# A scratch tensor's layout and the number of its loads: attention and FFN kernel on one Trainium2 core

## The chip, the core and the metric

The kernel runs on one NeuronCore of one Trainium2 chip. The metric is device time in microseconds (us) of one execution; three executions were timed. Of the engines, PE is TensorE (matmul), DVE is VectorE, ACT is ScalarE, POOL is GpSimd, and SP is SyncE, whose queue issues every DMA of this kernel. The profile shows one of the three timed executions.

## The reference, cut to what matters

The input `x` has 8 sequences of 2048 tokens of 256 features. A gated delta rule (a linear attention with a 16 x 16 state for each of 16 heads) is followed by two layer norms and a gated FFN:

```python
x_act = tanh(x);  static_out = x_act @ W.T      # q = k = x_act by heads, v = static_out by heads
for t:                                          # for each of 8 sequences x 16 heads
    S = lam * S
    u = beta * (v_t - S^T k_t)
    S = S + k_t u^T;  o_t = S^T q_t
y = static_out + o
x = layernorm(x + layernorm(y) * gamma + beta_ln)
x = layernorm(x + (silu(x @ wg.T) * (x @ wu.T)) @ wd.T)
```

## The kernel before

The recurrence over tokens is done in chunks of C = 16 tokens. 128 partitions hold 8 sequences (B) x 16 tokens, and one step of the main loop handles NW = 4 such chunks, so there are NS = 32 steps of T = 64 tokens. In each chunk the rule becomes: multiply the keys by the state, subtract that from the values, multiply by the inverse of a unit triangular 16 x 16 matrix, and update the state. The four chunks of a step follow one another (w = 0 to 3), each with three rounds of 32 small matmuls into PSUM bank `pc`, with DVE and ACT work between them. That is the serial recurrence.

The triangular matrix comes from products of keys with keys (the "gram" matrices): for each sequence b, head h and chunk n, a 16 x 16 matrix over tokens i and j. PE makes it with partitions (b, i) and free axes (h, j, n), in `gs`. To invert all matrices at once DVE wants partitions (b, h) and free axes (i, j, n), in `gh`. This exchange of h and i goes through DRAM: `sp_store_gram` writes `gs` to the scratch tensor `scr_g`, and `sp_load_gram` reads it back as `gh`. Both are 512 KB a step. DVE then masks `gh` (L410), ACT copies it to `tt` (L649), and DVE eliminates (L426, L431) to get the inverse, which goes through another scratch tensor, `scr_t`, into the block-diagonal stationary tile `tb`.

The program is a software pipeline written out by hand. In step s, while the recurrence of step s runs, the engines also prepare step s+1 (gram matrices, inverse, static output), load, take tanh of and transpose the keys of step s+2, and finish the norms and the FFN of steps s-1 and s-2. Each engine has one function (`pe_step`, `dve_step`, `act_step`, `pool_step`, `sp_step`) that fixes its order, and works strictly in that order. They meet at semaphores: `n_of(name, q)` is the count that semaphore `name` has when step q is done, and `PER` says by how much each grows in a step; a DMA adds 16.

SP's order in a step is: two stores of the transposed keys to `scr_x` (L929), eight loads of `xb` (L947) and eight of `e` (L938), one for each sequence; four loads of the residual (L992); two stores of the inverse to `scr_t` (L969) and, when these have landed, eight loads of `tb` for chunks 0 and 1 (L977); eight copies of scaled keys into `kb` (L986); the gram store (L955); eight loads of `tb` for chunks 2 and 3 (L977); the gram load (L962); four loads of the next `x` into `xa` (L920); four stores of finished output (L1000); and eight copies into the other half of `kb` (L986). That is 66 DMAs.

Two consumers matter besides the gram matrices. ACT's tanh (L606) waits for the `xa` loads and stands in ACT's order ahead of the update of chunk 2. ACT's copy of the static output (L635) writes into the tile from which the output stores of the same step read, so it waits until these four stores have landed:

```python
            if g == 0:
                act.wait_ge(SEM["res"], n_of("res", q - 2))
                act.wait_ge(SEM["out"], n_of("out", q - 3))
```

Here q is s+1, so `q - 3` is the output that step s stores. PE's transposes of the keys of step s+2 wait for that copy, DVE's `xt` (L390) for the transposes, and SP's first store of the next step (wait at L924) for `xt`.

Of the kernel before, what the change touches and what calls it, by code (L numbers as in the profile page):

```python
# [5 lines left out]
F32 = mybir.dt.float32  # L6
# [7 lines left out]
B, L, D = 8, 2048, 256  # L14
H, DH = 16, 16
C = P // B
NW = 4
T = NW * C
# [17 lines left out]
def build(nc, x, W, ln_gamma, ln_beta, eta, lam_logit, w_gate, w_up, w_down, out):  # L36
# [8 lines left out]
    with ctx:  # L45
        def sb(name, shape, dt=F32):
            return ctx.enter_context(nc.sbuf_tensor(name, shape, dt))

        def sem(name):
            return ctx.enter_context(nc.semaphore(name))  # L50
# [27 lines left out]
        gh = sb("gh", [P, C, C, NW])  # L78
# [42 lines left out]
        pd = ctx.enter_context(nc.psum_tensor("pd", [P, 512], F32))  # L121

        scr_x = nc.dram_tensor("scr_x", [2, 2, P, B, T], F16).ap()
        scr_g = nc.dram_tensor("scr_g", [C, B, H, T], F32).ap()
        scr_t = nc.dram_tensor("scr_t", [B, 2, H, C, T], F16).ap()

        PER = dict(
            xin=64, xa=1, xtp=2, xth=2, xt=2,
            sq=1, nr=1, nb=1, k16h=2, k16=2,
            xtd=32, e=128, xb=128, vp=2, v=2,  # L130
            gp=4, ga=4, g=4, gd=16, gh=16,
            tf=29, tc=1, t1=1,
            t16h=2, t16=2, td0=16, td1=16, tb0=128, tb1=128, kb0=128, kb1=128,
            kp=4, r1=4, r0=4, rh=4, r=4,
# [8 lines left out]
        SEM = {name: sem("s_" + name) for name in PER}  # L143
# [8 lines left out]
        def n_of(name, q, k=None):  # L152

            k = PER[name] if k is None else k
            if k <= 0:
                q, k = q - 1, k + PER[name]
            return q * PER[name] + k if q >= 0 else 0
# [792 lines left out]
        def sp_store_gram(sp, q, p):  # L950
            sp.wait_ge(SEM["g"], n_of("g", q))
            sp.sem_inc(s_hop, 1)
            sp.wait_ge(SEM["gh"], n_of("gh", q - 1))

            sp.dma_start(scr_g.rearrange("i b h t -> b i (h t)"),  # L955
                         gs[:, :, :, :].rearrange("p h j n -> p (h j n)")).then_inc(SEM["gd"], 16)

        def sp_load_gram(sp, q, p):
            sp.wait_ge(SEM["gd"], n_of("gd", q))
            sp.sem_inc(s_hop, 1)  # L960
            sp.wait_ge(SEM["tf"], n_of("tf", q - 1))
            sp.dma_start(gh[:, :, :, :].rearrange("p i j n -> p i (j n)"),  # L962
                         scr_g.rearrange("i b h t -> (b h) i t")).then_inc(SEM["gh"], 16)

        def sp_store_inverse(sp, q, p, g):
            sp.wait_ge(SEM["t16"], n_of("t16", q, g + 1))
# [35 lines left out]
        def sp_step(sp, s, p):  # L1002
            if live(s + 1):
                sp_store_keys(sp, s + 1, 1 - p, 0)
                sp_store_keys(sp, s + 1, 1 - p, 1)
                sp_spread_packed_keys(sp, s + 1, 1 - p)
                sp_spread_keys(sp, s + 1, 1 - p)
            if live(s - 1):
                sp_load_residual(sp, s - 1, 1 - p)
            if live(s):  # L1010
                sp_store_inverse(sp, s, p, 0)
                sp_store_inverse(sp, s, p, 1)
                sp_load_inverse(sp, s, p, 0)
                sp_load_kb(sp, s, p, 1)
            if live(s + 1):
                sp_store_gram(sp, s + 1, 1 - p)
            if live(s):
                sp_load_inverse(sp, s, p, 1)
            if live(s + 1):
                sp_load_gram(sp, s + 1, 1 - p)  # L1020
            if live(s + 2):
                sp_load_x(sp, s + 2, p)
            if live(s - 2):
                sp_store_out(sp, s - 2, p)
            if live(s + 1):
                sp_load_kb(sp, s + 1, 1 - p, 0)
# [178 lines left out]
```

## Time and profile before

| | us |
|---|---|
| three executions | 1822.38, 1826.87, 1828.82 |
| median | 1826.87 |
| the profiled execution | 1828.82 |
| its span in the trace | 1827.0 |
| outside the span | 1.8 |

No engine is busy all the time: the page gives DVE 78%, PE 76%, ACT 60% and POOL 43% of the span. Issuing DMAs is not counted as busy, so SP has no row there; it is seen in the chain of waits, where its queue is written SPq, and in the timeline. The rows of the trace that matter stand in groups further down. In a timeline row, the first number is the start from the span's beginning, the second the time from the first instruction's start to the last one's end, then engine, line, operation, tiles and count; brackets give the idle time before it and what ended it.

### The profile page before, as it was taken

The page shows a single profiled execution, that of the slowest core. Times are in us where ns is not written, and L with a number is a line of the kernel's source. Part 1 is how long each engine was busy: PE and PEld are TensorE (multiplying, and loading weights), DVE is VectorE, ACT ScalarE, POOL GpSimd, SP SyncE. Part 2 cuts the span into 40 slices and gives each one's busy share as a digit, 9 for nine tenths or more (in the row PEclk, how much of TensorE's full clock was granted, in tenths as well). Part 3 has the DMA queues.
Part 4 walks back from the last instruction along what each step waited for, and adds up shares of the span by engine and source line. Part 5 has one row for each costly group of instructions (what it writes and reads, how often), then busy time and mean ns, then how long its engine had stood idle before and what let it go on. Part 6 is the DMA issues. An engine that isn't in the chain of part 4 may idle for free.

```text
span 1827.0 us, 53670 instructions
## 1 busy us (share of the span) xinstructions
PE 1387.4 (76%) x21032; PEld 1075.2 (59%) x21032; DVE 1423.6 (78%) x3479; ACT 1099.6 (60%) x2339; POOL 784.0 (43%) x1106
## 2 busy tenths in 40 slices
PE   1254888788888878887888788788888878888764
PEld 0244666666666656666666566666666666666542
DVE  8267888888888888887888888787888887878741
ACT  0233666666756666666666666676666666766544
POOL 6012444445444444454444444444434435444442
PEclk9855888888998888889898888898988888988877
DMA  2455555555555455555655565455445665454200
GB/s 69 82 105 112 98 110 121 116 109 116 114 117 108 105 119 121 107 117 114 114 110 106 113 122 109 110 116 113 104 107 118 124 106 116 113 112 97 67 24 24
DMA packets 700541, 190.98 MB, mean 105 GB/s; under 512 B 620160, under 2 KB 687744, under 8 KB 700288
## 3 DMA queue, kind: packets, MB, share of 16 engines
q1 hardware_dynamic: 700288, 187.55, 49.7%
q8 instruction: 165, 2.70, 0.7%
q14 instruction: 88, 0.72, 0.1%
HBM read 103.55 MB, written 67.11 MB: 93 GB/s over the span
## 4 chain that ended last, share of the span: by engine, by line
SPq 30%; PE 22%; DMA 19%; DVE 13%; issue 8%; ACT 7%; POOL 1%; ACTq 0%; POOLq 0%; DVEq 0%
PE pc L175 9%; SPq L977 8%; DMA scr_t<-t 6%; SPq L938 6%; SPq L947 6%; SPq L986 5%; DMA scr_x<-xt 3%; PE pd L272 3%; SPq L992 3%; DMA scr_g<-gs 2%; PE pf L220 2%; PE pu L246 2%; DMA y_out<-v 2%; PE pf L209 2%; DMA xa<-L_attn_x 2%
## 5 line engine op out<-in xcount | busy, mean ns | idle before, releaser
L879 POOL TENSOR_TENSOR hlo<-gate,hhi 128x512 f16<-128x512 f32 x192 | 228.7, 1193 | 327.9 <-ACT hhi L710 327.5
L175 PE MATMUL pc<-R,tb 128*128 128x32 f16 x4096 | 158.1, 189 | 158.9 <-DVE R L362 139.3
L175 PEld LDWEIGHTS pc<-R,tb 128*128 128x128 f16 x4096 | 147.2, 118 | 178.3 <-DVE R L362 154.0
L175 PE MATMUL pc<-S,e 128*128 128x32 f16 x4096 | 157.1, 186 | 66.9 <-DVE S L383 66.8
L175 PEld LDWEIGHTS pc<-S,e 128*128 128x128 f16 x4096 | 151.6, 118 | 84.2 <-DVE S L383 77.0
L209 PEld LDWEIGHTS pf<-xb,e 128*128 128x128 f16 x4096 | 152.4, 118 | 64.7 <-DMA e<-scr_x 47.6
L209 PE MATMUL pf<-xb,e 128*128 128x32 f16 x4096 | 156.2, 191 | 41.3 <-DMA e<-scr_x 39.9
L272 PE MATMUL pd<-wd_t,hhi 128*128 128x256 f16 x768 | 175.4, 275 | 13.9 <-DVE xr L481 8.5
L175 PEld LDWEIGHTS pc<-U,kb 128*128 128x128 f16 x4096 | 154.0, 118 | 52.8 <-DVE U L370 50.6
L175 PE MATMUL pc<-U,kb 128*128 128x32 f16 x4096 | 159.8, 190 | 26.4 <-DVE U L370 26.4
L272 PE MATMUL pd<-wd_t,hlo 128*128 128x256 f16 x768 | 175.1, 275 | 0.0
L246 PE MATMUL pu<-x1hi,wu_t 128*128 128x512 f16 x384 | 156.2, 407 | 19.5 <-DVE x1lo L468 12.6
L431 DVE TENSOR_TENSOR tt<-tt,gs 128x56 f32<-128x56 f32 (+6 forms) x448 | 157.8, 352 | 15.4
L475 DVE SCALAR_TENSOR_TENSOR gate<-pu,gate 128x512 f32<-128x512 f32 x192 | 130.7, 681 | 49.1 <-ACT gate L704 29.8
L220 PE MATMUL pf<-w_t,xt 128*128 128x256 f16 x1024 | 162.7, 313 | 0.3 <-DVE gs L416 0.3
L840 POOL TENSOR_TENSOR bu<-U 128x256 f32<-128x256 f16 x128 | 88.2, 689 | 172.2 <-DVE U L370 171.8
L597 ACT ACTIVATE S<-Sp 128x256 f16<-128x256 f32 x128 | 53.3, 416 | 170.6 <-DVE Sp L376 170.2
L426 DVE TENSOR_TENSOR gs<-tt,gh 128x56 f32<-128x56 f32 (+6 forms) x448 | 144.9, 323 | 13.4 <-ACT tt L649 1.1
L246 PE MATMUL pu<-x1lo,wu_t 128*128 128x512 f16 x384 | 154.2, 401 | 0.0
L246 PE MATMUL pg<-x1hi,wg_t 128*128 128x512 f16 x384 | 147.6, 384 | 1.6 <-ACT gate L704 1.3
L246 PE MATMUL pg<-x1lo,wg_t 128*128 128x512 f16 x384 | 146.6, 382 | 0.0
L704 ACT ACTIVATE gate<-pg 128x512 f32<-128x512 f32 x192 | 114.0, 594 | 52.3 <-POOL hlo L879 37.4
(118 smaller groups left out, 3280.1 us busy)
## 6 DMA issues: line engine op xcount, KB each, us to landing
xa<-L_attn_x SPq DMA_DIRECT2D x128, 128.0 KB
scr_x<-xt SPq DMA_DIRECT2D x64, 256.0 KB, 2.1
xb<-scr_x SPq DMA_DIRECT2D x256, 64.0 KB, 2.9
e<-scr_x SPq DMA_DIRECT2D x256, 64.0 KB, 3.7
scr_g<-gs SPq DMA_DIRECT2D x32, 512.0 KB
gh<-scr_g SPq DMA_DIRECT2D x32, 512.0 KB, 4.0
kb<-k SPq DMA_DIRECT2D x512, 32.0 KB, 2.3
scr_t<-t SPq DMA_DIRECT2D x64, 256.0 KB
```

The source lines that it names most:

```text
L175: last = pe.matmul(pc2[:, :, cols], stationary(h, a), moving[:, :, cols], start=a == 0, stop=a == 1)
L209: last = pe.matmul(pf[n % 2][:, 2 * h * C:2 * (h + 1) * C].rearrange("p (z j) -> p z j", z=2), E[p][:, ez, h, :, :, n].rearrange("p b i -> ...
L220: last = pe.matmul(pf[g][:, (n % 2) * D:(n % 2 + 1) * D], xt[:, half, xz, :, :, n].rearrange("p b i -> p (b i)"), w_t[:, half, wz, :], sta ...
L246: last = pe.matmul(bank[:, :], wt[:, half, t * P:(t + 1) * P], xp[:, half, :], start=half + part == 0, stop=half + part == 2)
L272: last = pe.matmul(pd[:, (n % 2) * D:(n % 2 + 1) * D], hp[:, t, n * P:(n + 1) * P], wd_t[:, t, :], start=n % 2 + t + part == 0, stop=n % 2 ...
L426: dve.tensor_tensor(tmp[:, m, 0:C - 1 - j, :], tt[:, m, j:j + 1, :].to_broadcast([P, j, C - 1 - j, NW]), gh[:, i, j, :][:, None].to_broadc ...
L431: dve.tensor_tensor(tt[:, m, i, :], tt[:, m, i, :], tmp[:, m, 0:C - 1 - j, :], ALU.add)\
L475: dve.scalar_tensor_tensor(gate[:, k, :], pu[k][:, :], W_SCALE * HS / XS, gate[:, k, :], ALU.mult, ALU.mult).then_inc(SEM["h"], 1)
L704: act.activation(gate[:, k, :], pg[k][:, :], ACT.Silu, scale=W_SCALE / XS).then_inc(SEM["si"], 1)
L879: pool.tensor_tensor(hlo[:, t, :], gate[:, t % 2, :], hhi[:, t, :], ALU.subtract).then_inc(SEM["hl"], 1)
L938: sp.dma_start(E[p][DH * b:DH * (b + 1), :, :, b].rearrange("k z h i n -> k (z h) (i n)"), src[:, :, b, :]).then_inc(SEM["e"], 16)
L977: sp.dma_start(tb[C * b:C * (b + 1), g, :, b].rearrange("j h i z m -> j h (i z m)"), scr_t[b, g].rearrange("h j t -> j h t")).then_inc(SEM ...
```

## The change

The scratch tensor `scr_g` changes its axes from (i, b, h, t) to (b, i, h, t). The store is written with the partition as one axis of 128, `(b i)`, where it had been 8 sequences by 16 tokens. The load is cut into eight, one for each sequence, each filling 16 partitions of `gh`, and the semaphore `gh` therefore grows by 128 in a step where it grew by 16. The bytes moved, the size of a contiguous piece (4 KB in the store, 256 bytes in the load) and every wait are the same.

```diff
-        scr_g = nc.dram_tensor("scr_g", [C, B, H, T], F32).ap()
+        scr_g = nc.dram_tensor("scr_g", [B, C, H, T], F32).ap()
...
-            gp=4, ga=4, g=4, gd=16, gh=16,
+            gp=4, ga=4, g=4, gd=16, gh=128,
...
             sp.wait_ge(SEM["gh"], n_of("gh", q - 1))
-
-            sp.dma_start(scr_g.rearrange("i b h t -> b i (h t)"),
+            sp.dma_start(scr_g.rearrange("b i h t -> (b i) (h t)"),
                          gs[:, :, :, :].rearrange("p h j n -> p (h j n)")).then_inc(SEM["gd"], 16)
 
         def sp_load_gram(sp, q, p):
             sp.wait_ge(SEM["gd"], n_of("gd", q))
             sp.sem_inc(s_hop, 1)
             sp.wait_ge(SEM["tf"], n_of("tf", q - 1))
-            sp.dma_start(gh[:, :, :, :].rearrange("p i j n -> p i (j n)"),
-                         scr_g.rearrange("i b h t -> (b h) i t")).then_inc(SEM["gh"], 16)
+            for b in range(B):
+                sp.dma_start(gh[H * b:H * (b + 1), :, :, :].rearrange("h i j n -> h i (j n)"),
+                             scr_g[b].rearrange("i h t -> h i t")).then_inc(SEM["gh"], 16)
```

SP's queue in one full step of the kernel before, from the stores of the inverse to the first store of the next step; each row is a line, the tiles, the shape as the DMA instruction carries it, and how many follow each other:

```order
L969 DMA scr_t<-t 8x16x1024 x2
L977 DMA tb<-scr_t 16x16x64 x8
L986 DMA kb<-k 16x16x64 x8
L955 DMA scr_g<-gs 8x16x1024
L977 DMA tb<-scr_t 16x16x64 x8
L962 DMA gh<-scr_g 128x16x64
L920 DMA xa<-L_attn_x 128x1x256 x4
L1000 DMA y_out<-v 8x16x256 x4
L986 DMA kb<-k 16x16x64 x8
L929 DMA scr_x<-xt 128x2x512 x2
```

The same place of SP's queue in the changed kernel:

```order
L969 DMA scr_t<-t 8x16x1024 x2
L977 DMA tb<-scr_t 16x16x64 x8
L986 DMA kb<-k 16x16x64 x8
L954 DMA scr_g<-gs 128x1024
L977 DMA tb<-scr_t 16x16x64 x8
L962 DMA gh<-scr_g 16x16x64 x8
L920 DMA xa<-L_attn_x 128x1x256 x4
L1000 DMA y_out<-v 8x16x256 x4
L986 DMA kb<-k 16x16x64 x8
L929 DMA scr_x<-xt 128x2x512 x2
```

Nothing changes its place. The gram store has the shape 128x1024 in place of 8x16x1024, and seven more DMAs stand between the loads of `tb` and those of `xa`. The orders of PE, DVE, ACT and POOL are the same in both kernels.

## Rows read from the trace of the kernel before

**Rows 1.** The page: busy time of the engines, and the chain by engine.
```profile
PE 1387.4 (76%) x21032; PEld 1075.2 (59%) x21032; DVE 1423.6 (78%) x3479; ACT 1099.6 (60%) x2339; POOL 784.0 (43%) x1106
...
SPq 30%; PE 22%; DMA 19%; DVE 13%; issue 8%; ACT 7%; POOL 1%; ACTq 0%; POOLq 0%; DVEq 0%
```

**Rows 2.** Waits of SP's queue: total us, times, longest us.
```profile
SPq L974 <- DMA scr_t<-t: 110.4, 32, 4.5
SPq L924 <- DVE xt L390: 67.4, 45, 7.4
...
SPq L1000 <- ACT v L690: 15.4, 36, 0.7
...
SPq L960 <- DMA scr_g<-gs: 6.1, 3, 5.4
SPq L920 <- DVE nb L402: 5.9, 12, 0.8
```

**Rows 3.** Timeline of SP's queue over one step.
```profile
1092.12 3.92 SPq L977 DMA_DIRECT2D tb<-scr_t  x8
...
1102.77 0.64 SPq L955 DMA_DIRECT2D scr_g<-gs  x1
1103.53 5.88 SPq L977 DMA_DIRECT2D tb<-scr_t  x8
1109.53 0.38 SPq L962 DMA_DIRECT2D gh<-scr_g  x1
1110.11 2.96 SPq L920 DMA_DIRECT2D xa<-L_attn_x  x4
1113.18 2.91 SPq L1000 DMA_DIRECT2D y_out<-v  x4
1116.21 5.32 SPq L986 DMA_DIRECT2D kb<-k  x8
1124.09 2.36 SPq L929 DMA_DIRECT2D scr_x<-xt  x2
...
1132.34 4.12 SPq L938 DMA_DIRECT2D e<-scr_x  x8
```

**Rows 4.** Timeline of SP, second and third load behind the gram store.
```profile
1103.94 1.85 SPq L977 DMA_DIRECT2D tb<-scr_t  x1
1105.85 1.10 SPq L977 DMA_DIRECT2D tb<-scr_t  x1
```

**Rows 5.** Issues by line: duration in ns, min/median/max; first and last start.
```profile
L929 SPq DMA_DIRECT2D scr_x<-xt x64: 360/386/1812, 52.3 to 1649.5; - x64
...
L955 SPq DMA_DIRECT2D scr_g<-gs x32: 627/634/1647, 74.3 to 1679.3; - x32
L962 SPq DMA_DIRECT2D gh<-scr_g x32: 376/377/1612, 80.4 to 1687.9; - x32
```

**Rows 6.** The page's DMA issues: KB each, median us from issue to landing.
```profile
scr_x<-xt SPq DMA_DIRECT2D x64, 256.0 KB, 2.1
xb<-scr_x SPq DMA_DIRECT2D x256, 64.0 KB, 2.9
...
gh<-scr_g SPq DMA_DIRECT2D x32, 512.0 KB, 4.0
...
tb<-scr_t SPq DMA_DIRECT2D x512, 32.0 KB, 2.1
```

**Rows 7.** Waits of the compute engines: total us, times, longest us.
```profile
ACT xa L606 <- DMA xa<-L_attn_x: 44.4, 13, 35.0
...
DVE gh L410 <- DMA gh<-scr_g: 14.2, 11, 6.6
...
ACT v L635 <- DMA y_out<-v: 8.4, 17, 0.8
```

**Rows 8.** The chain of waits, output stores of two neighbouring steps: start, us.
```profile
1012.12 4.12 DMA y_out<-v
...
1063.62 5.12 DMA y_out<-v
```

## The prediction, made before the changed kernel ran

> **What bounds the kernel now.** I read the page first. No compute engine is near full: DVE 78%, PE 76% [rows 1]. The chain that ended last is spent by 30% in SP's queue and by 19% in DMAs [rows 1], so the question is how full SP is. SP's timeline answers that: over the 31.6 us from 1092.12 to the start of the key store at 1124.09, the queue issues almost without a gap [rows 3]. The only idle piece is between the end of the `kb` copies (1116.21 + 5.32 = 1121.53) and 1124.09, 2.6 us. Then I read SP's own waits [rows 2]. It waits 110.4 / 32 = 3.45 us a step for the two stores of the inverse to land, which nothing hides, and 67.4 / 32 = 2.1 us a step for `xt`. Apart from that `xt` wait SP has no slack. The first to the last gram load lie 80.4 to 1687.9 apart [rows 5], which is 31 steps of 51.9 us. PE and DVE are each busy about 44 us of a step (1387.4 / 32 and 1423.6 / 32). So SP's queue and the serial recurrence bound the step together, each waiting for the other at a few points.
>
> The points at which the engines wait for what SP issues behind the gram store are three [rows 7]. DVE's mask waits for `gh` 11 times; without the first, 6.6 us, that is 7.6 us in 10 steps. ACT's tanh waits for `xa` 13 times; without the first, 35.0 us, it is 9.4 us in 12 steps. ACT's copy of the static output waits for the output stores to land 17 times, 8.4 us in all, and these landings stand in the chain of waits with 4.12 and 5.12 us [rows 8]. More than half the steps have one of the last two at its limit.
>
> **The change part by part.** Three prices, all on SP's queue.
>
> *Seven more issues.* The gram load is now one issue of 0.38 us [rows 5]. Eight loads with the same shape, 16x16x64, take 3.92 us as a group where nothing obstructs them (the loads of `tb` at 1092.12), and the eight `e` loads, with twice the rows each, take 4.12 us [rows 3]. I take 4.0, so this adds 4.0 - 0.4 = +3.6 us between the start of the first gram load and that of `xa`. Bounds +3.5 and +3.75. It lies on the queue in full, since SP is idle nowhere before the `xa` and `y_out` issues.
>
> *The store's own issue.* The gram store takes 0.63 us to issue, the key store, whose outer axis is 128, takes 0.39 [rows 5]. The new form has outer axis 128: -0.25 us, bounds 0 and -0.25.
>
> *What the store does to the issues behind it.* This is the larger item, and it is easy to miss. The same eight `tb` loads take 3.92 us ahead of the gram store and 5.88 us behind it [rows 3]. The second takes 1.85 us and the third 1.10 [rows 4], and the third ends at 1106.95, which is 4.2 us after the store began to issue. The queue is held until the store has gone far enough, and that costs 1.96 us. What would a store of outer axis 128 do? From below: the key store moves 256 KB in that form and lands in 2.1 us [rows 6], so 512 KB lands between 2.1 and 4.2 us after its issue. The third `tb` load would end unhindered about 0.4 + 0.1 + 3 x 0.48 = 1.9 us after the store's start. So the lift is at most the whole 1.96 us and at least nothing (4.2 stays 4.2). I take -1.8, near the full value, for this reason: the gram load, 512 KB with outer axis 128, is followed by four `xa` issues that take 2.96 us, where the four output stores behind them take 2.91 [rows 3]. A 128-row transfer of the same bytes thus hardly holds back what follows.
>
> The Trainium skill, page "DMA: Bandwidth & Descriptors", section "Why a DMA increments its semaphore by 16 and not by 1", says that a DMA runs on the largest number of engines, up to 16, that divides the slowest axis of both sides; by that the store went over 8 engines and now goes over 16. By that rule the drain of 4.2 us would become 2.1, and the sum below would stay as it is, within 0.2 us a step. The 4.2 us against 2.1 for half the bytes do not contradict it and do not prove it.
>
> The sum for what stands behind the gram load on SP is +3.6 - 0.25 - 1.8 = **+1.55 us a step**. For `gh` itself it is another sum. Its loads begin 0.25 + 1.8 = 2.05 us earlier. The one load lands 4.0 us after its issue [rows 6]. Of the eight, the last issues 7 x 0.5 = 3.5 us after the first and lands 2.1 us (as `tb`, 32 KB) to 2.9 us (as `xb`, 64 KB) after that [rows 6]: 5.6 to 6.4 us, I take 6.0. So `gh` is complete 2.0 later by its loads and 2.05 earlier by their start: **0 us**, bounds -0.4 and +2.4. The gram load waits for the store to land; SP now gets there 0.4 + 0.1 + 3.9 + 0.1 = 4.5 us after the store's start, and at most 4.2 is needed, so that wait stays hidden.
>
> What of the 1.55 us reaches the step? `xa` and the output stores are both 1.55 us late. Some of it is covered: SP waits 15.4 / 32 = 0.5 us a step for the output itself [rows 2], and 5.9 us in 12 steps for DVE ahead of `xa` [rows 2]. In the half of the steps in which tanh or the static copy already waited, about 1.55 - 0.5 = 1.05 us goes straight into ACT's order, behind which stand the update of chunk 2, the transposes and `xt`. In the other half I take 0.5 us, since there the unknown slack has to be used first. The mean is 0.8 us. It then passes on: SP's slack ahead of the key store (2.1 us a step) covers SP's own delay of 1.55, but not a late `xt`, because everything SP does after that hangs on `xt`. So 31 steps x 0.8 = **+25 us**. The profiled execution took 1828.8 us, so the changed kernel would take 1854 by its measure. That execution lies 2 us above the median of the three, so I predict **1852 us**. The form of this case, with 0.25 to 1.3 us a step, reaches from 1835 to 1867.
>
> **The rivals.**
>
> *The store holds the queue as long as before* (slower still). If the hold comes from the 4 KB rows or from writing to DRAM, and not from the form with outer axis 8, nothing of the 1.96 us is lifted. Then SP is late by 3.6 - 0.25 = 3.35 us, less 0.5 of cover, 2.85 x 31 = +88 us: about 1915. Rows 4 show the hold but not its cause. For it: no store in the trace has both 512 KB and the outer axis 128. Against it: the gram load of that form holds almost nothing back. The Trainium skill, page "DMA: Bandwidth & Descriptors", section "Rules for kernel authors", also advises against cutting transfers ("under 64 KB you're paying mostly overhead"), and 64 KB is just the size of each new load; the rows have its price already, 0.5 us for each issue.
>
> *Cover takes it all* (no change). If the lift is the full 1.96 and the eight loads take 3.9, SP is late by 3.5 - 0.25 - 1.96 = 1.3 us, and 0.5 is covered by the wait for the output. The remaining 0.8 us is hidden if the tanh and the static copy have that much slack in most steps and the 12 and 17 waits in rows 7 (0.8 and 0.5 us each) are only the ends of a spread. Then 1827, give or take 5.
>
> *The store on a broader path speeds up its neighbours* (faster). The place is the landing of the output stores, which have the form with outer axis 8 too and land in 4.12 to 5.12 us [rows 8]. If that spread comes from traffic piled up ahead of them, of which the gram store is a part, each step could gain up to 1.0 us there, and the 7.6 us of waits for `gh` could go as well, if `gh` arrives up to 0.4 us earlier. It decides once the landing gains more than the 1.05 us that SP loses. With 1.55 us gained, -0.5 x 31 = -15 us: 1812. Against it: the store begins at 1102.77 and the first output store at 1113.18 [rows 3], 10.4 us later, when a store that holds the queue for 4.2 us is gone.
>
> **How the numbers follow.** The forecast has a chance of 0.50, the store that still holds 0.17, full cover 0.16, faster 0.17. The range goes from 1815 to 1895. It leaves out most of the case at 1915 and half of the case at 1812, together about 0.2, and it takes in a hold that is lifted by only half. A change below 0.3%, 5.5 us, cannot be told from none here. So faster 0.17, within it 0.16, slower 0.67.
>
> **What would show it.** In the changed kernel's profile: the eight gram loads as a group of 3.9 to 4.1 us; the gram store's issue at 0.38 us; the `tb` loads behind it at 4.0 to 4.4 us where they took 5.88, with no issue of 1.85 us among them; first gram load to step's first `xa` issue 4.1 us. Waits for `gh` should stay near 14 us, those for `xa` and for `y_out` should grow together, by some 20 us without the first of `xa`. SP's wait for `xt` should shrink. I am wrong in the largest term if the `tb` group stays at 5.9 us, and in the last step, the cover, if SP is 1.5 us late and the waits of ACT nonetheless don't grow.

## The result, and the profile after

| | before | changed |
|---|---|---|
| median of the timed executions, us | 1824.6 (1817.1 to 1828.8, 4 runs) | 1877.3 (1870.1 to 1882.2, 4 runs) |
| profiled execution, us | 1828.8 | 1866.6 |
| its span, us | 1827.0 | 1864.9 |
| step (first to last gram load / 31), us | 51.86 | 53.17 |

The changed kernel is slower: ratio 1.029, 95% interval 1.024 to 1.034. The same program was timed a second time, as one of the experiments below, with 1.023 (1.019 to 1.028). So the loss is 40 to 55 us in timed executions, and 38 us between the two profiled ones.

The page of the changed kernel: busy time, the chain by engine and by line, and two rows of the DMA issues (KB each, median us to landing).

```profile
PE 1401.9 (75%) x21032; PEld 1080.7 (58%) x21032; DVE 1424.7 (76%) x3479; ACT 1100.3 (59%) x2339; POOL 782.9 (42%) x1106
...
SPq 39%; DMA 18%; PE 16%; DVE 10%; issue 8%; ACT 7%; POOL 1%; ACTq 0%; POOLq 0%; DVEq 0%
SPq L977 11%; DMA scr_t<-t 7%; SPq L986 6%; SPq L962 5%; PE pc L175 5%; SPq L947 4%; SPq L938 4%; DMA y_out<-v 4%; DMA xa<-L_attn_x 3%; PE pf L232 3%; SPq L920 3%; SPq L992 2%; DMA scr_x<-xt 2%; PE pd L272 2%; PE pg L240 2%
...
scr_g<-gs SPq DMA_DIRECT2D x32, 512.0 KB, 2.9
gh<-scr_g SPq DMA_DIRECT2D x256, 64.0 KB, 2.2
```

SP's queue has gone from 30% of the chain [rows 1] to 39%, and L962, the gram load, has 5% where it was not in the row before. No compute engine executes more instructions. PE's busy time rises by 14 us with the same 21032 matmuls, while its mean granted clock fell from 0.848 to 0.824. No run holds the clock fixed, so its share of the 38 us was not measured; but PE's part of the chain fell from 22 to 16%.

The timeline of SP's queue over one step, to be read against [rows 3]:

```profile
1119.76 3.84 SPq L977 DMA_DIRECT2D tb<-scr_t  x8
...
1129.59 0.53 SPq L954 DMA_DIRECT2D scr_g<-gs  x1
1130.24 4.91 SPq L977 DMA_DIRECT2D tb<-scr_t  x8
1135.26 3.81 SPq L962 DMA_DIRECT2D gh<-scr_g  x8
1139.19 2.66 SPq L920 DMA_DIRECT2D xa<-L_attn_x  x4
1141.97 2.66 SPq L1000 DMA_DIRECT2D y_out<-v  x4
1144.76 5.30 SPq L986 DMA_DIRECT2D kb<-k  x8
1153.01 2.38 SPq L929 DMA_DIRECT2D scr_x<-xt  x2
```

Both effects are there: the eight gram loads take 3.81 us, and the `tb` group behind the store takes 4.91 where it took 5.88. The held issues have become shorter, but are not gone; these are the second and the fifth of the group:

```profile
1130.64 0.75 SPq L977 DMA_DIRECT2D tb<-scr_t  x1
...
1132.48 1.19 SPq L977 DMA_DIRECT2D tb<-scr_t  x1
```

A third effect is smaller. The first `xa` issue behind the gram load was held in the kernel before, and is not in the changed one (1.06 against 0.68 us on average):

```profile
1110.11 0.98 SPq L920 DMA_DIRECT2D xa<-L_attn_x  x1
...
1139.19 0.68 SPq L920 DMA_DIRECT2D xa<-L_attn_x  x1
```

Where the time is felt is seen in the waits of the compute engines (total us, times, longest), against [rows 7]:

```profile
ACT xa L606 <- DMA xa<-L_attn_x: 75.1, 30, 35.1
...
ACT v L635 <- DMA y_out<-v: 22.0, 28, 2.0
...
DVE gh L410 <- DMA gh<-scr_g: 11.3, 12, 4.8
```

Tanh's wait without the first went from 9.4 to 40.0 us and now comes in 29 later steps, where it was 12; the static copy's went from 8.4 to 22.0. Together that is 44 us more, near the 41 us by which 31 steps grew. DVE's wait for `gh` did not grow. SP's own waits, against [rows 2]:

```profile
SPq L974 <- DMA scr_t<-t: 110.6, 32, 4.9
SPq L924 <- DVE xt L390: 77.0, 62, 7.2
...
SPq L1000 <- ACT v L690: 3.2, 8, 0.6
```

SP hardly waits for the output any more and never for DVE's `nb`, whose row is gone: it is late for both. The view counts some output waits too long (one that it ends at 1114.36 belongs to an issue that began at 1113.89), so the gaps of the timeline are the better measure: between the four output issues SP stands 0.35 us a step before and 0.15 in the changed kernel, and ahead of the first `xa` issue 0.34 and 0.13.

### The profile page after: what moved, and what is told of

Its sections match the earlier page's. It is cut to its first block, busy times and chain, and to the rows that moved or that the text cites. A ratio compares the mean times of both kernels' runs of the same rounds, so it can differ in the third digit from the quotient of the medians.

```text
span 1864.9 us, 53894 instructions
## 1 busy us (share of the span) xinstructions
PE 1401.9 (75%) x21032; PEld 1080.7 (58%) x21032; DVE 1424.7 (76%) x3479; ACT 1100.3 (59%) x2339; POOL 782.9 (42%) x1106
## 4 chain that ended last, share of the span: by engine, by line
SPq 39%; DMA 18%; PE 16%; DVE 10%; issue 8%; ACT 7%; POOL 1%; ACTq 0%; POOLq 0%; DVEq 0%
SPq L977 11%; DMA scr_t<-t 7%; SPq L986 6%; SPq L962 5%; PE pc L175 5%; SPq L947 4%; SPq L938 4%; DMA y_out<-v 4%; DMA xa<-L_attn_x 3%; PE pf L232 3%; SPq L920 3%; SPq L992 2%; DMA scr_x<-xt 2%; PE pd L272 2%; PE pg L240 2%
```

## The experiments

Each is judged by its ratio to the kernel before and by two lengths from its trace: the step, and the *stretch* of SP's queue from the gram store's start to the end of the last output store's issue, as a mean over the 25 to 27 steps that begin between 200 and 1600 us. Here they are together; the sections below take them up. The last six kernels also change SP's queue outside the stretch, so their step does not go by the stretch alone; where ACT issues the store, the stretch has no like start.

| kernel | ratio (95%) | stretch, us | step, us |
|---|---|---|---|
| before | 1 | 14.07 | 51.86 |
| changed | 1.029 (1.024 to 1.034) | 15.37 | 53.17 |
| store form alone | 0.992 (0.989 to 0.995) | 13.61 | 51.26 |
| eight loads alone | 1.052 (1.048 to 1.056) | 16.88 | 54.73 |
| changed, once more | 1.023 (1.019 to 1.028) | 15.47 | 53.05 |
| seven small extra DMAs | 1.066 (1.061 to 1.070) | 17.74 | 55.57 |
| two small extra DMAs | 1.025 (1.021 to 1.029) | 15.19 | 53.22 |
| changed, rows padded | 1.053 (1.048 to 1.057) | 17.18 | 55.09 |
| store issued by ACT | 1.034 (1.028 to 1.040) | - | 53.96 |
| store and load issued by ACT | 1.042 (1.036 to 1.047) | - | 54.10 |
| residual loads moved | 1.030 (1.028 to 1.032) | 14.18 | 53.43 |
| changed, residual loads moved | 1.047 (1.041 to 1.053) | 15.29 | 54.38 |
| form of `scr_t` | 0.993 (0.990 to 0.996) | 14.08 | 51.20 |
| changed, form of `scr_t` | 1.014 (1.011 to 1.018) | 15.44 | 52.82 |

### The store's form alone

The edit is against the changed kernel. It reads the old addresses out of the new layout, so the inverse is computed from other matrices; the work is the same.

```diff
-            for b in range(B):
-                sp.dma_start(gh[H * b:H * (b + 1), :, :, :].rearrange("h i j n -> h i (j n)"),
-                             scr_g[b].rearrange("i h t -> h i t")).then_inc(SEM["gh"], 16)
+            flat = scr_g.rearrange("b i h t -> (b i h t)")
+            old = flat.rearrange("(i b h t) -> i b h t", i=C, b=B, h=H)
+            sp.dma_start(gh[:, :, :, :].rearrange("p i j n -> p i (j n)"),
+                         old.rearrange("i b h t -> (b h) i t")).then_inc(SEM["gh"], 16)
```

> Only the store of the change: axis 128, new layout; the gram load stays one DMA of 128x16x64 at the addresses it had before. So gh gets the values of other matrices (the inverse is computed from wrong data, all work is done). Theory A (SP's queue decides; a store with outer axis 8 holds the queue): the tb loads behind the store take about 4.3 to 4.7 us in place of 5.9, the xa and output stores come some 1.5 us earlier, the waits of tanh, static copy and mask nearly vanish; the time falls by 10 to 35 us against before (ratio 0.98 to 0.995). Theory B (the hold is shown but sits in SP's slack): tb group shorter, time within 5 us of before, SP waits longer for xt and for DVE's nb.

Measured: 1809.8 us, ratio 0.992. The `tb` group behind the store takes 4.67 us on average (before: 6.28). Its waits:

```profile
SPq L920 <- DVE nb L402: 42.2, 29, 2.6
...
SPq L1001 <- ACT v L690: 21.8, 41, 0.8
```

SP reaches the `xa` loads 1.7 us earlier and then waits 1.3 us a step for DVE's `nb` (5.9 us in all before [rows 2]), so that only 0.46 us of the stretch and 0.60 us of the step are left of the gain. The store's form is worth something by itself, but the next wait takes most of it.

### The eight loads alone

Against the kernel before:

```diff
-            sp.dma_start(gh[:, :, :, :].rearrange("p i j n -> p i (j n)"),
-                         scr_g.rearrange("i b h t -> (b h) i t")).then_inc(SEM["gh"], 16)
+            for b in range(B):
+                sp.dma_start(gh[H * b:H * (b + 1), :, :, :].rearrange("h i j n -> h i (j n)"),
+                             scr_g[:, b].rearrange("i h t -> h i t")).then_inc(SEM["gh"], 16)
```

> Only the eight loads of the change: layout and store as before. Theory A: SP late by 3.7 us a step and nothing given back by the store, so slower than the changed kernel: about +3.2 x 31 = +99 us against before (ratio 1.045 to 1.06). Theory B (the loads themselves, 64 KB each over 16 partitions, are what costs, and the store's form is worth nothing on the path): the same as the changed kernel, ratio 1.029.

Measured: 1923.2 us, ratio 1.052, +96 us against the +99 expected. The stretch grew by 2.81 us and the step by 2.87. With the first experiment this splits the change: +2.9 us a step from the loads. The store gives back 1.6 us of that when SP is late, though only 0.6 when it is not. But `gh` comes late here as well, so this kernel does not show by which path the lateness reaches the step:

```profile
DVE gh L410 <- DMA gh<-scr_g: 47.2, 31, 8.2
```

### Place in DRAM or outer axis

The first kernel meant for this wrote the store with three axes again on the new layout:

```diff
-            sp.dma_start(scr_g.rearrange("b i h t -> (b i) (h t)"),
+            sp.dma_start(scr_g.rearrange("b i h t -> b i (h t)"),
```

> The changed kernel with the new layout and the eight loads, but the store written as 8x16x1024 again; the bytes go to the same contiguous 512 KB. If the outer axis of the DMA decides the hold: tb group behind the store 5.9 us, time as with the eight loads alone (ratio 1.045 to 1.06). If it is the contiguous place in DRAM that shortens the store: tb group 4.7 us, time as the changed kernel (1.029).

Measured: 1870.4 us, ratio 1.023. It told nothing of the question. Since b and i lie one behind the other in that tensor, the build folded them, and the instruction carried 128x1024 as before. Its `tb` group took 4.61 us. It serves as the second timing of the changed kernel. The next one keeps the axes apart by padding:

```diff
-        scr_g = nc.dram_tensor("scr_g", [B, C, H, T], F32).ap()
+        scr_g = nc.dram_tensor("scr_g", [B, C + 1, H, T], F32).ap()[:, 0:C]
...
-            sp.dma_start(scr_g.rearrange("b i h t -> (b i) (h t)"),
+            sp.dma_start(scr_g.rearrange("b i h t -> b i (h t)"),
```

> The changed kernel, but the scratch tensor has one unused row of 4 KB behind each sequence's 16, so that the store cannot be folded into one axis of 128 and is carried as 8x16x1024; the eight loads are the same. (In the earlier kernel meant for this, the store was folded to 128x1024 all the same, so it was the changed kernel once more.) If the outer axis decides the hold: tb group behind the store 5.9 to 6.3 us, time as with the eight loads alone, ratio 1.045 to 1.06. If the place in DRAM decides: tb group 4.7 us and ratio 1.023 to 1.03.

Measured: 1922.1 us, ratio 1.053. SP's timeline in that kernel:

```profile
1170.17 0.63 SPq L954 DMA_DIRECT2D scr_g<-gs  x1
1170.92 5.95 SPq L977 DMA_DIRECT2D tb<-scr_t  x8
1177.01 3.79 SPq L962 DMA_DIRECT2D gh<-scr_g  x8
```

The store takes 0.63 us to issue and the group behind it 5.95, as in the kernel before, though each sequence's 64 KB are now contiguous. So the outer axis of 8 or 128 makes the hold, not the place in DRAM. The rule of the Trainium skill ("DMA: Bandwidth & Descriptors", section "Why a DMA increments its semaphore by 16 and not by 1"), by which the slowest axis sets the number of engines, 8 against 16, fits this. The trace also records when a store's semaphore is updated, and that agrees: 9 updates for each store in the kernel before and the padded one, the first 1.05 us after the store's start and the other eight between 5.3 and 6.7 us; 16 updates in the changed kernel, between 2.7 and 2.9 us (medians). No run shows the engines one by one.

DVE's wait for `gh` is 57.0 us here, so the path to the step is as open as with the eight loads alone.

### Issues without bytes

The kernel before, with seven loads of 4 KB into an unused tile behind the single gram load. They count on the same semaphore, so DVE's mask waits for them too:

```diff
+            for b in range(7):
+                sp.dma_start(dum[H * b:H * (b + 1), :], scr_g[:, b, 0, :]).then_inc(SEM["gh"], 16)
```

> Before, with its single gram load, and behind it seven more small DMAs (16 rows of 256 bytes each from the same scratch tensor into an unused tile, 4 KB each), which add SP issues and nearly no bytes. gh is awaited with them. Theory A (time of SP's issues is the price, not bytes or partitions): as the eight loads alone, ratio 1.04 to 1.06. Theory C (the smaller pieces on 16 partitions, their landing or DMA contention are the price): within 0.5% of before.

Measured: 1946.8 us, ratio 1.066, somewhat above what was expected. The timeline, and the mask's wait:

```profile
1135.26 0.38 SPq L963 DMA_DIRECT2D gh<-scr_g  x1
1135.68 4.16 SPq L966 DMA_DIRECT2D dum<-scr_g  x7
1139.95 2.64 SPq L921 DMA_DIRECT2D xa<-L_attn_x  x4
```

```profile
DVE gh L411 <- DMA dum<-scr_g: 57.8, 32, 8.2
```

Seven DMAs of 4 KB take 4.16 us here and 4.51 on average, more than the 3.8 us by which the eight loads of 64 KB take longer than the big one (4.24 for 0.46). So it is the issues that cost, not the bytes; by the late `xa` and output or by the late mask, this run does not tell. It also showed a mistake of mine: the gram load in one piece does hold short issues behind it (0.61 us each on average where a `tb` load has a median of 0.45), and the first `xa` issue, free of hold here, takes 0.68 us against 1.06 before. With two:

> Before with two extra small DMAs (4 KB each) behind its gram load. With seven of them the stretch of SP's queue from the gram store to the last output store grew by 3.7 us and the step by 3.7 us. Theory A (no slack: from the first extra issue on, only SP's waits for the output and for DVE's nb, about 0.6 us a step, cover anything): two issues of 0.5 to 0.6 us add 1.1 to 1.3 us, 0.6 covered, so +0.5 to +0.7 us a step, +15 to +22 us (ratio 1.008 to 1.012). Theory D (slack of 1 us or more, as my cover for half the steps assumed): within 5 us of before.

Measured: 1872.9 us, ratio 1.025, well above the range expected. The two issues took 1.93 us on average and not 1.1, for the same reason. The stretch grew by 1.12 us: the first `xa` issue gave back 0.37, and SP's waits for `nb` and the output 0.22 each. The step grew by 1.36. DVE waited 20.6 us for the mask's input (before: 14.2 [rows 7]), so this run is nearly free of that second path, and it shows no slack of a microsecond.

### The store issued by ACT

```diff
             if live(s + 1):
                 act_gram(act, s + 1, 1 - p, 3)
+                sp_store_gram(act, s + 1, 1 - p)
...
-            if live(s + 1):
-                sp_store_gram(sp, s + 1, 1 - p)
```

> Before, with the gram store issued by ACT right behind its fourth gram copy, where ACT is idle for 1.8 us, and not by SP. Form, layout and single load as before. Theory A with the hold in SP's own queue: SP loses the 0.63 us of the issue and the 2 us of hold, tb group 3.75 to 4.3 us; gram load waits for the store to land; the step gets shorter until DVE's nb gates xa, ratio 0.985 to 0.995, like the store's form alone (0.992). If the hold sits in the DMA engines, whoever issues: tb group stays near 5.9 us and ratio 0.995 to 1.0.

Measured: 1885.2 us, ratio 1.034 (1.028 to 1.040), slower and outside what either theory expected. The `tb` group on SP's queue still took 6.50 us on average, with no gram store in that queue, so the hold does not sit in SP's own queue but in something that the queues of SP and ACT share; what that is, no run shows. And the store now starts before the last `kb` copies are issued:

```profile
ACT k L628 <- DMA kb<-k: 120.5, 28, 7.0
```

In the kernel before this wait was 30.2 us in 27 times. The trace of one step shows its place, ACT's issue and what follows it:

```profile
1037.01 0.60 ACTq L956 DMA_DIRECT2D scr_g<-gs  x1
1038.01 0.42 ACT L597 ACTIVATE S<-Sp 128x256 f16<-128x256 f32 x1 [1.81 <-DVE Sp L376]
1044.40 0.83 ACT L628 ACTIVATE k<-xa,kcol 128x512 f16<-128x512 f32 x1 [5.98 <-DMA kb<-k]
```

ACT had to wait 6 us for eight small copies. The last of them was issued 0.5 us behind the store and took 6.9 us to land; the seven ahead of it took 2.2 to 3.0. With the load issued by ACT as well:

> As the last one, and the single gram load issued by ACT too, behind its squares. SP then has 64 DMAs a step. Theory A: gh lands earlier and SP's stretch shrinks by 0.5 us more, but xa is gated by DVE's nb by then, so at most a little more than the last kernel: ratio 0.98 to 0.995. Rival: ACT waits for the store's landing in front of the rest of chunk 1 and so delays the recurrence, ratio above 1.0.

Measured: 1902.9 us, ratio 1.042 (1.036 to 1.047). The rival held: ACT also waited 40.7 us, in 18 times, for the store to land.

### Residual loads moved into SP's idle time

Before, with three of the four residual loads issued a step ahead, behind the second group of `kb` copies, into a tile with seven slots in place of four:

```diff
             if live(s - 1):
-                sp_load_residual(sp, s - 1, 1 - p)
+                sp_load_residual(sp, s - 1, 1 - p, range(3, 4), 1)
...
                 sp_load_kb(sp, s + 1, 1 - p, 0)
+            if live(s):
+                sp_load_residual(sp, s, p, range(0, 3), 2)
```

> Before, with three of the four residual loads moved out of the stretch of SP's queue that lies between the key store and the output stores: they are issued a step ahead, behind the kb copies, where SP is idle for 1.7 us waiting for xt. Their tile is doubled for that (3 of its 4 chunks). Theory A (the step is the loop key store, SP's issues up to the output stores, static copy, transposes, xt, key store, with no slack in it): the three issues are 2.0 us less in the loop, so the scratch stores of keys to the inverse come 2.0 us sooner; part is lost again to waits for DVE (inverse, gram, nb) that then come last. Step 0.6 to 1.7 us shorter, ratio 0.97 to 0.99. Theory E (only what stands behind the gram store matters, what stands ahead of it is bound by DVE's inverse): SP just waits longer for the inverse at its store, ratio 0.995 to 1.0.

Measured: 1876.8 us, ratio 1.030 (1.028 to 1.032). Both theories were wrong. The timeline, and SP's wait for the key store's landing:

```profile
1153.38 1.98 SPq L997 DMA_DIRECT2D res<-L_attn_x  x3
1155.91 1.15 SPq L934 DMA_DIRECT2D scr_x<-xt  x2
1160.37 4.03 SPq L952 DMA_DIRECT2D xb<-scr_x  x8
```

```profile
SPq L952 <- DMA scr_x<-xt: 108.9, 32, 4.5
```

The issues did fit into the idle time. But their 384 KB were then in flight when the key store was issued, and SP waits for that store to land: 56.5 us in the kernel before, 108.9 here, 1.6 us a step. The `e` loads come later by that, PE waits for them (84.9 us in place of 39.9), and SP waits for the gram matrices (70.4 in place of 12.6). On the changed kernel the same edit:

> The changed kernel with the same three residual loads moved out of the loop. Theory A: it takes 0.6 to 1.8 us a step back, ratio to before 0.99 to 1.015 (changed kernel 1.023 to 1.029). Theory E: 1.02 to 1.03.

Measured: 1903.9 us, ratio 1.047 (1.041 to 1.053), worse in the same way.

### The same form for the other scratch tensor

Against the kernel before:

```diff
-        scr_t = nc.dram_tensor("scr_t", [B, 2, H, C, T], F16).ap()
+        scr_t = nc.dram_tensor("scr_t", [2, B, H, C, T], F16).ap()
...
-            sp.dma_start(scr_t[:, g].rearrange("b h j t -> b h (j t)"),
+            sp.dma_start(scr_t[g].rearrange("b h j t -> (b h) (j t)"),
...
-                             scr_t[b, g].rearrange("h j t -> j h t")).then_inc(SEM[f"tb{g}"], 16)
+                             scr_t[g, b].rearrange("h j t -> j h t")).then_inc(SEM[f"tb{g}"], 16)
```

> Before, with the outer-axis part of the change done to the other scratch tensor alone: scr_t gets the axes (half, b, h, j, t), so that each store of the inverse is carried as 128x1024 and not as 8x16x1024. The number of DMAs, the loads' shapes and every wait stay; scr_g and the gram DMAs are as before. Theory A (outer axis 128 lands sooner, and SP's queue ahead of the output stores passes on to the step): the two issues fall from 1.4 to 0.9 us, SP's wait for their landing from 3.45 to 1.7 to 2.2 us a step, nothing hides either: 1.5 to 2.2 us less a step, minus what then waits for the compute engines (inverse, gram, nb): 0.6 to 1.8 us, ratio 0.965 to 0.99. Theory F (the landing is bound by the write to DRAM and not by the form): the wait stays above 3 us, ratio 0.99 to 1.0.

Measured: 1809.5 us, ratio 0.993 (0.990 to 0.996); the step is 51.20 us. This is a complete version of the kernel, and it beats both. But the gain is smaller than expected, and the wait tells why:

```profile
SPq L974 <- DMA scr_t<-t: 104.4, 32, 4.8
```

It fell from 110.4 only to 104.4 us, so the landing did not become faster by half. The issues did get shorter, here in ns, min/median/max:

```profile
L969 SPq DMA_DIRECT2D scr_t<-t x64: 332/372/1304, 102.9 to 1696.8; - x64
```

The median was 631 ns before. On average the pair of issues fell from 1.46 to 0.98 us and the idle time behind it, until the first `tb` load, from 3.63 to 3.49. What SP waits for there is the landing of the first of the two stores (wait at L974), so a shorter second issue alone would only have made the wait longer. That landing came 0.6 us sooner after the first store's start, and that is the gain: the step is 0.66 us shorter. Why it is not more is open. Four residual loads of 128 KB go out just ahead of these stores; in the kernel before with three of the four moved away the same wait was

```profile
SPq L979 <- DMA scr_t<-t: 97.4, 32, 4.1
```

which is 0.4 us a step less than before, so these loads explain a part at most. On the changed kernel:

> The changed kernel with the same edit of scr_t. Theory A: the changed kernel's ratio of 1.023 to 1.029 falls by 0.015 to 0.04, to 0.985 to 1.01. If what remains of SP's stretch behind the gram store decides alone: 1.02 to 1.03 as the changed kernel.

Measured: 1845.6 us, ratio 1.014 (1.011 to 1.018), which is 0.9 to 1.4% below the changed kernel and a little above the range expected.

## Why the prediction came out as it did

The sign was right, and so were the two large effects on SP's queue; what of them reaches the step was not. The size was half of what was timed, 25 us against 38 in the profiled execution and about 50 in the timed ones. Term by term, as means over the steps between 200 and 1600 us:

| term, us a step | predicted | measured |
|---|---|---|
| eight loads in place of one | +3.6 | +3.71 |
| SP's wait for `nb`, ahead of `xa` | 0 | -0.21 |
| the store's issue | -0.25 | -0.03 |
| hold on the `tb` group | -1.8 | -1.58 |
| sum, at the first `xa` issue | +1.55 | +1.88 |
| hold of the big gram load on `xa` | 0 | -0.37 |
| SP's wait for the output | -0.5 | -0.21 |
| sum, at the last output store | +1.05 | +1.30 |
| reaches the step | +0.8 | +1.32 |

**The eight loads.** Right within 0.1 us.

**SP's waits.** The output wait of 0.5 us a step was taken from [rows 2], which count it too long; 0.21 us was there to be given up, and as much again in the wait for `nb`, which I left out of the sum. That the stretch behind the first `xa` issue still shrank by 0.58 us, near the 0.5 forecast, is luck: 0.37 of it is a held issue, as said below.

**The store's issue.** Missed by 0.2 us. Its shortest issue did fall, but the mean did not, as the trace's durations for that line show:

```profile
L954 SPq DMA_DIRECT2D scr_g<-gs x32: 343/525/1449, 73.5 to 1718.7; - x32
```

Before it was 627/634/1647 [rows 5]. Half of the new ones take over 525 ns, longer than the key store's median of 386 that I had taken for it.

**The hold.** The cause I weighed, outer axis 8 against 128, is shown by the padded kernel. The size was 0.2 us too large: I had read the `xa` issues behind the big gram load as free of hold, but the first of them took 1.06 us on average and takes 0.68 with eight loads. So a 128-row transfer holds a little, too, and the removal of that hold is a term of its own, -0.37 us, that the sum had at nothing. I had also taken the end of the hold, 4.2 us after the store's start, for about the time at which the store is done. By its semaphore the store lands 6.7 us after its start (median), and SP reached the gram load at 7.2, so its wait for the landing was hidden by 0.5 us and no more. It stayed hidden in the changed kernel, where SP gets there at 5.6 us, because the store then lands at 2.9.

**The cover.** This is the step that failed. I let the full 1.05 us through only in the half of the steps in which tanh or the static copy had waited before, and 0.5 us in the other half, for a slack that I had not measured. The runs show none. In the changed kernel, where `gh` is not late, +1.30 us of stretch gives +1.32 of step; in its second timing +1.40 gives +1.19; with two extra DMAs +1.12 gives +1.36; with the store's form alone -0.46 gives -0.60. The waits of ACT that were to grow by some 20 us grew by 44. The three larger ones agree (+2.81 gives +2.87, +3.11 gives +3.23, +3.67 gives +3.71) but do not isolate this path, since DVE waits 47 to 58 us for `gh` in them. Only what lies inside the stretch, waits of SP itself and held issues, covered anything. That an engine which had not waited in a step was just in time for its next wait, and not early, is my reading; no run separates the wait of tanh from that of the static copy, or takes out the lower granted clock (0.824 against 0.848). The loop closes over SP: a late output store makes a late `xt`, and this a late key store, from which the whole queue starts again.

**`gh` itself.** I had it unchanged, and it was: 11.3 us of waits against 14.2. In the kernel with eight loads and the old store it was 47.2 us, so the earlier start was indeed what balanced the longer group, though at other sizes: the loads began 1.6 us earlier and not 2.05.

**The wait for `xt`.** I expected SP's wait for it to shrink; it grew from 67.4 to 77.0 us, as SP's lateness came back to it in full through ACT, PE and DVE. (The 31.6 us from 1092.12 to 1124.09, from which the prediction starts, are 32.0; nothing rests on that.)

**The rivals.** A store that holds as before was priced at +88 us; the two kernels in which it does came to +95 and +96, and their stretch grew by 3.11 and 2.81 where 2.85 us was priced. Since `gh` was late in both as well, which the price left out, the close agreement of the times is in part luck. Full cover and the faster case have nothing in the runs that speaks for them. The timed loss, 53 us, is above that of the profiled execution, 38, which was the fastest of the changed kernel's five; the second timing gave 43. The rest, about 10 us, I can't explain from one trace.

## What to carry to other kernels

If one queue issues nearly all the time, count every issue on it as time, and pass it on to the step in full, as it did here, except for what that queue itself waits for further down, and read such waits from the gaps of its timeline. A DMA cut into eight costs seven issues, here 0.5 us each, however few bytes they move; a layout that lets a store go out with 128 as its outer axis is worth having only if it doesn't need such a cut, as for `scr_t`, where it cost nothing and gained 0.7%. And before work is moved into a queue's idle time, ask which store's landing is waited for right behind it.

## What the runs showed of the hardware that I had not expected

- A store of 512 KB with outer axis 8 holds the issues behind it until 4.2 us after its start, and SP's issues are held, too, when ACT's queue issues the store (`tb` group 6.50 us). It lands 6.7 us after its start; with outer axis 128 it lands in 2.9 us.
- Outer axis 8 or 128 changes the issue time as well: 631 against 372 ns for the same 256 KB store.
- A DMA issue over 16 partitions takes nearly the same for 4 KB (median 0.42 us) as for 64 KB (0.45 us); seven of 4 KB behind a 512 KB load took 0.61 us each on average.
- 384 KB of loads in flight ahead of a 512 KB pair of stores raised the wait for their landing from 1.8 to 3.4 us a step.
